# A recommendation tower on one core: ten small tables by one-hot products, pair products as squares of sums

**Profiler page.** One profiled execution on the slowest core, in us unless ns is written; L12 is line 12 of the kernel. 1 busy time (PEld: TensorE's weight loads), 2 busy tenths in 40 slices (PEclk: granted clock), 3 DMA queues, 4 the chain that ended last, 5 costly groups with the idle time before them and its releaser, 6 DMA issues.

```text
span 1005.2 us, 16560 instructions
## 1 busy us (share of the span) xinstructions
PE 799.5 (80%) x4544; PEld 656.1 (65%) x4544; DVE 687.8 (68%) x1058; ACT 585.5 (58%) x1084; POOL 653.1 (65%) x628
## 2 busy tenths in 40 slices
PE   0047577888888898988988888887898889898997
PEld 0023366676767777777867676766676777787775
DVE  5037776776878686878788768777686868795211
ACT  1034566475847575757566656756484748575643
POOL 7777777777777777777777777777777775000000
PEclk9998688988998999999899999998898999999999
DMA  6023231424242324242332324242424232322000
GB/s 208 7 53 76 50 92 40 106 61 95 71 94 70 90 69 97 69 92 73 67 89 65 89 67 94 60 101 48 96 70 94 69 89 70 87 69 40 4 5 0
DMA packets 59020, 72.55 MB, mean 72 GB/s; under 512 B 18642, under 2 KB 29266, under 8 KB 58811
## 3 DMA queue, kind: packets, MB, share of 16 engines
q1 hardware_dynamic: 38970, 66.61, 24.8%
q0 software_dynamic: 19968, 5.15, 5.4%
HBM read 10.87 MB, written 0.01 MB: 11 GB/s over the span
## 4 chain that ended last, share of the span: by engine, by line
POOL 64%; issue 20%; PE 9%; DMA 3%; DVE 1%; ACT 1%; SPq 1%; POOLq 0%; DVEq 0%; ACTq 0%
POOL X L358 64%; DMA Z<-LEFT 2%; PE bank L739 2%; PE bank L689 1%; PE bank L690 1%; PE bank L691 1%; PE bank L705 1%; PE bank L698 1%; PE bank L699 1%; PE bank L700 1%; DVE ZL L543 1%; SPq L307 0%; PE bank L753 0%; PE bank L692 0%; DMA X<-tbl,idx 0%
## 5 line engine op out<-in xcount | busy, mean ns | idle before, releaser
L358 POOL DMA_INDIRECT X<-tbl,idx x624 | 652.9, 1046 | 192.2 <-issue 189.9
L490 ACT ACTIVATE ZH<-Z 128x512 fp32r<-128x512 f32 (+1 forms) x448 | 280.7, 628 | 175.9 <-DVE Z L589 157.0
L543 DVE TENSOR_TENSOR ZL<-Z,ZH 128x512 fp32r<-128x512 f32 x384 | 265.1, 690 | 20.0 <-ACT ZH L490 18.0
L664 PE MATMUL bank<-ZH,W0H 128*128 128x512 f32 x384 | 225.8, 588 | 11.2 <-DVE ZL L543 10.9
L589 DVE TENSOR_TENSOR Z<-LEFT,Z 128x512 f32<-128x512 f32 x192 | 133.6, 696 | 114.9 <-DMA Z<-LEFT 113.2
L739 PEld LDWEIGHTS bank<-G,W 128*128 128x128 f32 x1248 | 172.8, 198 | 33.5 <-ACT G L409 18.8
L589 DVE TENSOR_TENSOR Z<-LEFT,bank 128x512 f32<-128x512 f32 (+1 forms) x256 | 173.5, 678 | 22.3 <-PE bank L650 13.7
L739 PE MATMUL bank<-G,W 128*128 128x128 f32 x1248 | 177.2, 283 | 10.3 <-ACT G L409 10.3
L665 PE MATMUL bank<-ZL,W0H 128*128 128x512 f32 x384 | 161.3, 420 | 0.0
L666 PE MATMUL bank<-ZH,W0L 128*128 128x512 f32 x384 | 160.6, 418 | 0.0
L409 ACT ACTIVATE G<-bank 128x320 f32<-128x320 f32 x256 | 107.9, 431 | 7.5 <-PE bank L771 6.0
(11 more groups left out here) (71 smaller groups left out, 817.6 us busy)
## 6 DMA issues: line engine op xcount, KB each, us to landing
Z<-LEFT SPq DMA_DIRECT2D x64, 216.0 KB
Z<-LEFT SPq DMA_DIRECT2D x64, 162.0 KB
XB<-X SPq DMA_DIRECT2D x128, 80.0 KB
X<-tbl,idx POOLq DMA_INDIRECT x624
Z<-LEFT SPq DMA_DIRECT2D x64, 156.0 KB
Z<-LEFT SPq DMA_DIRECT2D x64, 100.0 KB
Z<-LEFT SPq DMA_DIRECT2D x64, 94.0 KB
Z<-LEFT SPq DMA_DIRECT2D x64, 40.0 KB
```

Source lines behind the costliest of these rows:

```text
L358: nc.gpsimd.indirect_dma_start(out=X[:, s, f * D:(f + 1) * D], out_offset=None, in_=tables[f], in_offset=bass.IndirectOffsetOnAxis(ap=idx[ ...
L490: A(ZH[0:rows(j), j, :], Z[0:rows(j), BUFFER[k % len(BUFFER)], :], ACT.Copy).then_inc(zh_done, 1)
L543: TT(ZL[:, j, :], Z[:, BUFFER[k % len(BUFFER)], :], ZH[:, j, :].bitcast(F32), ALU.subtract).then_inc(zl_done, 1)
L664: MM(out, W0H[:, j, :], ZH[:, s, :], start=(j == 0), stop=False)
```

**Starting point.**

- time of the profiled execution (span): 1005.2 us
- PE busy: 799.5 us (80%)
- VectorE busy: 687.8 us (68%)
- GpSimd busy: 653.1 us (65%)
- ScalarE busy: 585.5 us (58%)
- chain that ended last: GpSimd 64%, issue 20%, PE 9%, DMA 3%
- TensorE idle until its first transposes: 59.4 us
- end of the last gathers' landing: about 848 us
- granted clock, mean: 0.92

**Task.**

```python
# 2048 samples, 39 tables of 1,000 to 125,000 rows of 16 values
e = jnp.stack([tbl_0[ids[:, 0]], ..., tbl_38[ids[:, 38]]], axis=1)      # [2048, 39, 16]
x0 = h = e
for W in (W0, W1):                                                      # 128 x 39*39, then 128 x 39*128
    Wr = W[:, :, 0].reshape(Hout, 39, h.shape[1])
    h = jnp.einsum('bfd,bqd,hfq->bhd', x0, h, Wr)                       # sums of products of pairs
    outs.append(h)
z = jnp.sum(jnp.concatenate(outs, axis=1), axis=2)                      # [2048, 256]
h = jnp.concatenate([z, dense_ctx], axis=1)                             # [2048, 272]
h = jnp.maximum(h @ W_top1 + b_top1, 0.0)                               # 512
h = jnp.maximum(h @ W_top2 + b_top2, 0.0)                               # 256
y = h @ W_top3
```

**Modification.**

- Ten tables of 1000 rows are no longer gathered. Their rows are kept on the chip as three bf16 parts (TP, 125 rows on the partitions by 8). For each tile VectorE compares the ids with the row numbers and writes one-hot matrices (OH), and TensorE picks the rows by 8 products of 48 columns per table, 80 per tile.
- A selection now has two ones in a column, so TensorE delivers the sum of two fields and ScalarE squares it: 2ab = (a+b)^2 - a^2 - b^2. The 39 pairs of a field with itself come first, and the weights are remixed once at the start with COMB. All 7 pair tiles of a chunk are selected (28 selections a tile, 20 before); the moves by DMA and the multiplications on VectorE are gone.
- VectorE, not ScalarE, rounds to fp32r, in copies of 1024 columns, two pair tiles at once; it subtracts in 1024 columns too.
- A tile is 14 steps of two pair tiles; layer 1 follows two steps behind the selections. All loops are unrolled. XB holds half a tile, so its spreading by DMA goes in two halves.

```diff
+SMALL = (4, 9, 13, 14, 15, 16, 18, 20, 23, 24)
+STEPS = 14
+LAG = 2
+OH_AT = (18, 22)
+XT_AT = (24, 26)
+HT_AT = (6, 7, 8, 9)
+G_AT = (10, 11, 12, 13, 14, 15, 16, 17, 22, 23, 24, 25, 25, 26, 27, 27)
+L2_AT = (6, 6, 6, 6, 7, 8)
+BUILD_B = {9: 4, 10: 4}
+BUILD_A = {11: 2, 12: 2, 13: 2}
+BUILD_A_LATE = (0, 1)
...
-                    if j in SHIFT:
-            TT(Z[0:rows(j), BUFFER[k % len(BUFFER)], :], LEFT[0:rows(j), c % 2, :], other, ALU.mult)
-            A(ZH[0:rows(j), j, :], Z[0:rows(j), BUFFER[k % len(BUFFER)], :], ACT.Copy)
...
+            for t in range(NT):                                    # GpSimd
+                at_least(pool, part_l, t - 1)
+                for f in range(NBIG):
+                    nc.gpsimd.indirect_dma_start(
...
+            def square(g, k):                                      # ScalarE
+                act.wait_ge(sums_filled, 2 * g + k + 1)
+                if k == 0:
+                    at_least(act, zl_done, g - NZ + 1)
+                A(Z[:, zslots(g).start + k, :], ring[(2 * g + k) % RING][:, :], ACT.Square).then_inc(z_done, 1)
...
+            def copy_small(t, half):
+                A(X3[:, :, :, f0:f0 + OH_HALF].rearrange("p d s f -> p (d s) f"),
+                  C_BANK[:, 0:OH_HALF * 3 * D].rearrange("p (f x) -> p x f", f=OH_HALF), ACT.Copy).then_inc(oh_copied, 1)
...
+            def high(g):                                           # VectorE
+                dve.wait_ge(z_done, 2 * g + 2)
+                ring_free(dve, g)
+                if g % 7 == 0:
+                    nc.vector.tensor_copy(ZF[0:RROWS, :, :], Z[0:RROWS, zslots(g), :]).then_inc(zh_done, 1)
+                else:
+                    nc.vector.tensor_copy(ZH[:, slots(g), :], Z[:, zslots(g), :]).then_inc(zh_done, 1)
...
+            def low(g):
+                    TT(ZL[:, slots(g), :], Z[:, zslots(g), :], ZH[:, slots(g), :].bitcast(F32),
+                       ALU.subtract).then_inc(zl_done, 1)
...
+            def convert(t):
+                nc.vector.tensor_copy(idxs[:, :], idxb[:, :]).then_inc(idxs_ready, 1)     # 1280 ids, int32 to int16
...
+            def build(t, half, js):
+                for j in js:
+                    nc.vector.tensor_scalar(
+                        OH[0:VR, j, :, :].rearrange("p s b -> p (s b)"),
+                        idxs[0:VR, half * OH_HALF * P:(half + 1) * OH_HALF * P], IOTA[0:VR, j:j + 1], None,
+                        op0=ALU.is_equal).then_inc(oh_built, 1)
...
+            def select(g, k):                                      # TensorE
+                if s == 0 and k == 0:
+                    pe.wait_ge(xt_drained, 2 * n + 2)
+                at_least(pe, z_done, 2 * g + k + 1 - RING)
+                MM(ring[(2 * g + k) % RING][:, :], SEL[:, j, :], XT[:, n % 2, :, DG * c:DG * c + DG],
+                   start=True, stop=True).then_inc(sums_filled, 1)
...
+            def layer1(g, k):
+                if k == 0:
+                    pe.wait_ge(zl_done, g + 1)
...
+                MM(out, W0H[:, j, :], ZH[:, z, :], start=False, stop=False)
+                MM(out, W0H[:, j, :], ZL[:, z, :], start=False, stop=False)
+                last = MM(out, W0L[:, j, :], ZH[:, z, :], start=False, stop=(r % 3 == 0 and k == 1))
...
+            def one_hot(t, half):
+                pe.wait_ge(oh_built, KT * (2 * t + half + 1))
+                for s in range(OH_HALF):
+                    for j in range(KT):
+                        last = MM(C_BANK[:, 3 * D * s:3 * D * (s + 1)], OH[0:VR, j, s, :],
+                                  TP[0:VR, j, OH_HALF * half + s, :, :].rearrange("p d x -> p (d x)"),
+                                  start=(j == 0), stop=(j == KT - 1))
...
+            for n in range(NT + 2):
+                for h in range(2 * STEPS):
+                    g = STEPS * n + h // 2
+                    if n < NT:
+                        select(g, h % 2)
+                    if LAG <= g < STEPS * NT + LAG:
+                        layer1(g - LAG, h % 2)
+                    side(n, h)      # one_hot, turn_x, X1, turn_h, outer, layer2, mlp at the steps above
```

More of the change, by code:

```diff
@@ L44 @@
 NG = P // NB
+HG = NG // 2
 FX = F + 1
@@ L57 @@
 BC = 512
+NC = B // BC
 DROWS = HL + DENSE
[L61 to L93, removed]
[4 rows of a table removed]
[L98 to L151, removed]
@@ new lines @@
+UNITS = 7
+SMALL = (4, 9, 13, 14, 15, 16, 18, 20, 23, 24)
+BIG = tuple(f for f in range(F) if f not in SMALL)
+ORDER = BIG + SMALL
+NS, NBIG = len(SMALL), len(BIG)
+VOCAB, KT = 1000, 8
+VR = VOCAB // KT
+OH_HALF = NS // 2
+STEPS = 14
+LAG = 2
+NZ = 3
+RING = 3
+X1_B_AT, X1_A_AT = 2, 12
+OH_AT = (18, 22)
[3 more added lines that the diff above has]
+L2_AT = (6, 6, 6, 6, 7, 8)
+SPLIT_AT = 9
+BUILD_B = {9: 4, 10: 4}
+CONVERT_AT = 11
@@ new lines, with pairs @@
+BUILD_A = {11: 2, 12: 2, 13: 2}
+BUILD_A_LATE = (0, 1)
+H_AT = (5, 8, 12, 15)
+MLP_FROM = 6
+def pairs():
+    every = [(i, i) for i in range(F)] + [(i, j) for i in range(F) for j in range(i + 1, F)]
+    left = np.full((PT, P), -1)
+    right = np.full((PT, P), -1)
+    place = {}
+    for n, (i, j) in enumerate(every):
+        tile, row = divmod(n, P)
+        place[i, j] = tile, row
+        for r in (row,) if tile < FULL else (HH + row, LH + row, HL + row):
+            left[tile, r], right[tile, r] = i, j
+    return every, left, right, place
@@ L215, in dlrm @@
[L215 to L220, removed]
+        ring = [ctx.enter_context(nc.psum_tensor(f"ring{n}", [P, NCOL], F32)) for n in range(RING)]
+        acc = [ctx.enter_context(nc.psum_tensor(f"acc{n}", [P, NCOL], F32)) for n in range(2)]
+        A_BANK = ctx.enter_context(nc.psum_tensor("side_a", [P, NCOL], F32))
+        B_BANK = ctx.enter_context(nc.psum_tensor("side_b", [P, NCOL], F32))
@@ L223, in dlrm, with unit_bank, ht_bank, g_bank @@
+        C_BANK = ctx.enter_context(nc.psum_tensor("side_c", [P, NCOL], F32))
+        turnb = C_BANK[:, :].bitcast(BF16)
+        def unit_bank(u):
+            return (ring + acc[:1])[u % 4][:, :]
+        def ht_bank(q):
+            return (A_BANK, B_BANK)[q % 2]
+        def g_bank(g):
+            return (A_BANK, B_BANK)[g % 2]
         s_in = sem("constants_loaded")
-        s_w = sem("weights_loaded")
+        s_w0 = sem("w0_loaded")
+        s_ts = sem("small_tables_loaded")
+        s_w, s_wt1 = sem("weights_loaded"), sem("wt1_loaded")
@@ new lines, in dlrm @@
+        idx_ready = sem("idx_ready")
+        idxb_ready = sem("small_ids_loaded")
+        idxs_ready = sem("small_ids_ready")
+        oh_built, oh_filled, oh_copied = sem("one_hot_built"), sem("one_hot_filled"), sem("one_hot_copied")
+        gathered = [sem(f"gathered{s}") for s in range(2)]
+        part_h, part_r, part_m, part_l = sem("part_h"), sem("part_r"), sem("part_m"), sem("part_l")
+        xt_filled, xt_drained = sem("xt_filled"), sem("xt_drained")
+        x1_filled, x1_drained, x1_low = sem("x1_filled"), sem("x1_drained"), sem("x1_low_done")
@@ L240, in dlrm @@
[L240 to L252, removed]
         m_filled, m_drained = sem("mlp_filled"), sem("mlp_drained")
         s_y = sem("y_stored")
[L256 to L275, removed]
-            else:
-                at_least(engine, z_used, FULL * chunk - FULL + j + 1)
+        NCONST, NWEIGHT = 3, 8
+        SPREAD = 16 * NB
+        def step_pair(g):
+            return 6 * (g // 7) + max(g % 7 - 1, 0)
+        def ring_free(engine, g):
+            if g % 7 == 0:
+                at_least(engine, z_used, step_pair(g) - 2)
+            else:
+                at_least(engine, z_used, step_pair(g) - RING + 1)
@@ L279, in dlrm, with slots, zslots @@
+        def slots(g):
+            k = 2 * (step_pair(g) % RING)
+            return slice(k, k + 2)
+        def zslots(g):
+            k = 2 * (g % NZ)
+            return slice(k, k + 2)
+        mlp_at = {h: h - MLP_FROM for h in range(MLP_FROM, MLP_FROM + 3 * UNITS)}
         block = ctx.enter_context(nc.Block())
@@ L324, in store @@
                 sp.dma_start(y[:, c * BC:(c + 1) * BC], YS).then_inc(s_y, 16)
-            def tile(t, half, n):
-                for step, k in enumerate(k for k in range(SLOTS) if k % PT in SHIFT):
-                    if n < NT:
-                        move(t, k)
-                    if n < NT - 2 and step == 4:
-                        sp.wait_ge(gathered[n % 2], half * (16 * F) + 16 * F)
-                        sp.dma_start(idx[:, n % 2, :], ids_v[bass.ds(t + 2, 1), :, :]
-                                     .rearrange("o p f -> (o p) f")).then_inc(idx_ready[n % 2], 16)
-                    if 1 <= n <= NT and step in (1, 2):
-                        spread(t - 1, step - 1)
@@ L351, in _ @@
-            sp.wait_ge(s_y, 16 * (B // BC))
+            sp.wait_ge(s_zero, 4)
+            small_ids(1)
+            for n in range(NT):
+                if n >= 1:
+                    spread(n - 1, 0)
+                if n + 2 < NT:
+                    small_ids(n + 2)
+                if n >= 1:
```

(316 more changed lines are left out.)

480 lines of the change are left out of this document (169 added, 311 removed), and 4 rows, old and new, of the table LEFT_OF_ROW.

**Outcome.** Run time went up by 1.4%.

The changed kernel takes 1019.28 us (median of four runs, 1018.69 to 1020.59) against 1004.83 us before (median of four; a fourth run came to the three named above); the ratio is 1.0135 with a 95% interval of 1.0103 to 1.0167. It is slower by about 14 us, clear of the noise but under 2%.

The account below looks back on a forecast made before the run. TensorE was to become the bound at 51 us a tile: 52 us for the first tile, 816 us for sixteen tiles and 92 us for the end make 960 us; it predicted 958 us, range 900 to 1015 us.

Parts of the forecast that it names:

- The gathers fall away as the bound: GpSimd: 29 gathers a tile instead of 39, 39.6 us instead of 53.3 us, below TensorE, which becomes the bound.
- TensorE's work comes to 51 us a tile: TensorE, each tile: 45.5 us before, plus 1.8 us for eight more selections and about 3.7 us for eighty one-hot products.
- forecast 3.7 us: TensorE, each tile: eighty one-hot products, taken from the 40-column expansions, 4.0 us busy for 88.
- VectorE needs about 40 us a tile, below TensorE, so it doesn't count: VectorE, each tile: lows about 17 us, drains 5.5 us, one-source work about 16 us at half the two-source rate.
- a dearer VectorE of 55 us a tile: VectorE's one-source work at the two-source rate, uneven steps holding TensorE up: about 1035 us; slower overall had chance 0.18.
- The start and the end: First tile 52 us, with 13.7 us less of gathers but more set-up; the end behind the last tile keeps 92 us.
- The rivals: Theories set for the experiments, without chances: TensorE's added selections and one-hot products, or ScalarE-VectorE hand-overs in splitting rows, set the time.

**Why the prediction was wrong.**

It forecast 958 us, a gain of 5%, and the kernel took 1019.3 us, a loss of 1.4%.

The main cause: VectorE's comparisons for the one-hot matrices stand bunched in the two steps in which it also splits the gathered rows, and there TensorE, the engine that now paces the kernel, waits 5.2 us a tile and then runs at half its clock (granted clock 0.50) for 5 us. The number that shows it: with the same work, and only the comparisons spread over four steps and the first one-hot products four half-steps earlier, the kernel took 983.6 us, 36 us less, and was faster than the kernel before (ratio 0.978). With the comparisons of all but the first tile left out it took 959.3 us in one execution, 60 us less; of these, no schedule that was run with all the comparisons in got back more than 38.

The step of the forecast that failed: it took sixteen tiles of TensorE's work alone, 51 us each, and put its waiting for VectorE at nothing, because VectorE's sum of work fits below 51 us.

Point by point:

- *The gathers fall away as the bound.* Right. GpSimd, with 29 gathers instead of 39, waited about 10.5 us in each tile for the split rows.
- *TensorE's work comes to 51 us a tile.* This stood for the whole tile, and here the step failed. The work was even sized about 4 us too high: the products pack into about 47 us when nothing is waited for, and forty one-hot products take 1.02 us, so eighty cost 2.0 us rather than the forecast 3.7 us. But the tile took 54.6 us, since 5.8 us of idle time and some 2 us of lower clock came on top. The two errors partly cancel: with the work sized right the forecast would have been further off.
- *VectorE needs about 40 us a tile, below TensorE, so it doesn't count.* The sum was right: 201.5 us busy in 300 us is 36.7 us a tile. The inference was wrong. VectorE's sum fits, its steps don't: around the splitting it had 6.8 us of work in 7 us, while TensorE was busy 1.8 us. The forecast named uneven steps only together with a dearer VectorE of 55 us a tile, which would give 1035 us; the steps alone were enough. That 1035 us lies nearer to the measured time than 958 us does is luck, since its condition did not hold. The Trainium skill, "VectorE: DVE Perf Modes", in the part on the perf-mode tiers, has copies and tensor-scalar operations within SBUF at up to two times the basic rate in fp32 and up to four times in bf16, and a two-tensor operation in fp32 at the basic rate. The trace agrees in direction: a 1024-column fp32 copy took 0.71 us against 1.22 us for the subtraction, and a 640-column 16-bit comparison 0.38 us.
- *The start and the end.* The start was nearly right: the first selection came at 53.3 us, where 52 us were forecast. The last two tiles and the end took 12 us longer than forecast.

| stretch | forecast, us | measured, us |
|---|---|---|
| to the first selection | 52 | 53.3 |
| first two tiles | 102 | 103.4 |
| next twelve tiles | 612 | 655.6 |
| last two tiles and the end | 194 | 205.7 |
| sum | 960 | 1018.0 |

Of the 58 us between the sum and the measured span, 44 us lie in the twelve steady tiles. Against the kernel before, the first MLP product came 6.0 us later (927.0 against 920.9 us), and from there to the end it took 6.6 us longer (90.9 against 84.3 us): TensorE waited twice for the MLP's input, 7.7 us in all where it had waited 3.6 us once, and 3.5 us longer than before at one of its last layers (3.95 against 0.42 us).

The rivals: the work added to TensorE is not what made the kernel slower, since all of it stayed in the runs of 983.6 and 959.3 us. The splitting of the rows is the other half of the same crowding on VectorE: moved to earlier steps alone it gave 988.3 us, together with the spread comparisons 981.3 us. By itself it is worth little: with the comparisons left out, moving it took the kernel from 959.3 to 953.2 us. The crowding is not everything either. With no comparisons and the early splitting most tiles were 49.2 us, and with seven in eight of the one-hot products gone as well the kernel still took 950.7 us; most of the time off TensorE came back as waits for the lows (VectorE's rest after rounding, ZL) and for the spreading of XB. What would set a tile below 49 us stays open.

**What to carry to other kernels.**

An engine whose work fits on average can still stall the one that paces: lay its work out step by step beside the slack of the software pipeline (here two steps, about 7 us) before calling it hidden. Work that may stand anywhere in a tile, such as building a table for the next one, should go in small portions into the steps that have room; that moved this kernel from 1.4% slower to 2.2% faster. And where several in-order engines hand work back and forth in the same steps, a wait of one holds everything queued behind it on the others.

**What the runs showed of the hardware.**

- A stall can cost TensorE more than its length. In the changed kernel it waited 3.40 us, worked 1 us and waited 1.77 us; in that second wait the granted clock fell, and it was 0.50 from 413 to 419 us. With the comparisons spread the waits were 1.1, 1.5 and 1.2 us in every tile, and the outcome varied: in 9 of 12 tiles the clock stayed at 1.00, and in 3 it fell to 0.50 for 3 to 6 us, as in this tile, where the forty one-hot products took 1.76 us instead of 1.16:

```profile
603.20 1.76 PE L662 MATMUL side_c<-TP,OH 125*128 125x48 bf16 x40 [1.18 <-DVE OH L508]
```

Over 400 to 700 us the clock was 0.93 in the changed kernel, 0.98 with the comparisons spread, and 1.00 with no comparisons and the early splitting, where no wait was longer than 0.6 us; but also 1.00 with both moves of the schedule, where waits of up to 1.5 us stayed.

- Gathers on GpSimd were slower in the changed kernel: 1.06 us each in the mean before, 1.24 us after. The comparisons alone don't explain it: the mean was 1.16 us with the comparisons left out, but 1.14 us with all of them, spread, and the splitting moved. One gather took 2.87 us, in GpSimd's timeline of the changed kernel, beginning among the four comparisons at 412.46 us:

```profile
412.82 2.87 POOL L300 DMA_INDIRECT X<-tbl,idx  x1 [10.53 <-DVE X L496]
415.99 0.94 POOL L300 DMA_INDIRECT X<-tbl,idx  x1 [0.30 <-issue]
```

The Trainium skill, "SBUF — State Buffer", in the part on who interferes with whom, says that VectorE in its two-port modes and GpSimd shut each other out for a whole instruction; the trace agrees in direction, with 16% on a gather, now that copies stand on VectorE in every step. No run kept the copies out, so that they are the cause isn't shown. It cost nothing here, since GpSimd had time to spare.

- Small products are cheap when they stand close together: forty one-hot products of 48 columns, each with its own weights, took 1.02 us at a granted clock of 1.00, some 25 ns each (404.20 us to 405.22 us, where the next product starts).
